# A tower over a compressed interaction network: another order of the loads on the DMA queue, and two semaphores for one

## The chip, the cores and the metric

The kernel runs on one core of one Trainium2 chip. The metric is the time of one execution on the device, in microseconds (us); lower is better. Times given for a kernel are the median of several executions, and beside it stands one execution that was taken with the hardware profiler.

## What is computed

The reference gathers, for each of 1024 batch rows, one row of 32 numbers from each of 32 tables. This gives e with shape (1024, 32 fields, 32 dims). Then come two layers of a compressed interaction network and a small dense tower:

```python
def _cin_forward(inputs, filters):
    x0 = inputs
    prev = inputs
    outs = []
    for W in filters:                       # (1, 32*32, 128), then (1, 32*128, 128)
        z = jnp.einsum('bhd,bmd->bhmd', x0, prev)
        b, h, m, d = z.shape
        z = z.reshape(b, h * m, d)
        cur = jax.nn.relu(jnp.einsum('bpd,pn->bnd', z, W[0]))
        prev = cur
        outs.append(cur)
    return jnp.sum(jnp.concatenate(outs, axis=1), axis=-1)      # (1024, 256)

h = jnp.concatenate([z, dense_ctx], axis=1)                     # z is the result above
h = jnp.maximum(h @ W_top1 + b_top1, 0.0)
h = jnp.maximum(h @ W_top2 + b_top2, 0.0)
y = h @ W_top3
```

All of it is float32.

## The kernel before

**Tiles.** The batch is cut into 8 blocks of 128 rows, and the 32 dims of each block into 8 groups of 4. One such group of 4 dims times 128 rows, 512 columns, is a tile; there are T = 64 of them, TPB = 8 to a block. In each tile the 16 pairs (at = 0 to 15) of the second layer are the frame into which all other work is set by hand-written positions.

**Second layer.** A pair is three matmuls into an A bank and three into a D bank of PSUM on PE (lines 953 to 955: the float32 product made out of high and low parts), four scalings of the A bank by ACT (line 540), and four operations of DVE that scale the D bank and add (line 815). POOL adds the pairs up (line 407). There are two A banks and three D banks, so PE can be ahead of ACT by no more than two pairs.

**First layer.** Its input is symmetric, so the products x[f] * x[f+s] are formed for shifts s from 1 to 16 only, and the squares are made apart. For tile t the kernel needs in SBUF, in the buffer xb[:, t % 2], five pieces of 128 x 512: the base (piece 0, four copies of the tile's 32 rows of x) and four rolled pieces (1 to 4), each with four shifted sets of these rows. `products` on DVE (line 717) multiplies the base with one rolled piece; ACT makes its high part (line 480), DVE its low part (line 722), and PE multiplies (lines 936 to 938). Tiles 0 and 1 are made on the chip. For every tile from 2 on, all five pieces are loaded from a buffer in DRAM, x_rows, by `load(t)` on the SP queue (lines 327 to 336): five DMAs of 256 KB.

**x_rows** is written block by block: PE transposes the gathered rows in tile 5 of the block before, at 8 and 11, ACT copies the halves out to x_t (line 450, the second at 12), and `write_x_rows(b)` on SP (line 318) writes them with eight DMAs. Every load that reads the new block waits for all of these (lines 333 and 341).

**Squares.** `load_four(n)` (lines 338 to 345) loads x of the four tiles 4n to 4n+3, one DMA of 256 KB into x_four. `square_four(n)` on ACT squares it twice (line 489 to z_bank, line 493 to sq_hi), in tile 4n-2 behind pair 7 (for n = 0: in tile 0, behind pair 3); DVE forms the low part sq_lo (line 735, `low_four`). ACT works in order: behind `square_four` stand the scalings of pair 8 and all that follows. `stack(t)` (lines 347 to 354) then takes one tile's 32 rows of these squares into z_stack with three DMAs of 64 KB, and PE's matmul of line 944, the last of the first layer for that tile, waits for them; it stands in tile t-1 behind pair 11.

**Who waits for the five pieces.** `base(t)` on ACT copies the base into x_bank (line 474) in tile t-2 behind pair 13. It waits for `loaded[t % 2]` to count all five DMAs. `products(t, 0)` follows on DVE in the same place, and `products(t, 1)` in tile t-1 behind pair 0; they wait for base(t) and for nothing of the DMAs.

**Order on the SP queue.** SP issues in program order and waits in order. The order is: write_x_rows(0), load_four(0), load(2), stack(1), and then for each t from 3 on (lines 370 to 378): stack(t-1); write_x_rows if t is a multiple of 8; load(t); load_four if t is a multiple of 4. load(t) waits until the low parts of tile t-1 are made (line 330; for t-1 = 6 that is tile 5, pair 8), since it writes over a buffer in use. For load_four(1), (3), (5) and so on x_rows was written long before; for load_four(2), (4), up to (14) write_x_rows stands right ahead of load(t) and load_four.

Of the kernel before, what the change touches and what calls it, by code (L numbers as in the profile page):

```python
# [36 lines left out]
CHUNKS = 4  # L37
# [36 lines left out]
def build_cin_tower(nc, dense_t, ids, tables, w0_pairs, w0_swapped, w0_last, w1, wt1, bt1, wt2, bt2, wt3, out):  # L74
    ctx = ExitStack()
    with ctx:
        def sb(name, shape, dt=F32):
            return ctx.enter_context(nc.sbuf_tensor(name, shape, dt))

        def sem(name):  # L80
            return ctx.enter_context(nc.semaphore(name))
# [13 lines left out]
        xb = sb("xb", [P, 2, CHUNKS + 1, C])  # L95
# [62 lines left out]
        def product_place(t, k):  # L158

            if t == 0:  # L160
                return spread_bank[0][k]
            if t == 1:
                return xb[:, 1, k + 1, :]
            return x_bank[:, :] if k == CHUNKS - 1 else z_bank[:, :]
# [34 lines left out]
        x_rows_out = sem("x_rows_out")  # L199
        four_in = sem("four_in")  # L200
        stacked = [sem("stacked0"), sem("stacked1")]
        loaded = [sem("loaded0"), sem("loaded1")]
        y_out = sem("y_out")
        ident_made = sem("ident_made")
        w0_summed = sem("w0_summed")
# [45 lines left out]
        def wait(eng, semaphore, value):  # L251

            if value > 0:
                eng.wait_ge(semaphore, value)
# [27 lines left out]
        def turns_in(t):  # L282
            return t % TPB == TURN_TILE and t // TPB + 1 < BT
# [7 lines left out]
        def kept(t):  # L291
            return len(KEEP_AT) * t // TPB + 1

        def loads_of(t):
            return 80 * (t // 2)

        block = ctx.enter_context(nc.Block())

        @block.sync
        def _(sp):  # L300
            sp.dma_start(ids_all[:, :, :], ids.rearrange("(t p) f -> p t f", p=P)).then_inc(ids_in, 16)
            sp.dma_start(w0_whole, w0_pairs.rearrange("p k n -> p (k n)")).then_inc(w0_in, 16)
            sp.dma_start(w0b, w0_swapped.rearrange("p k n -> p (k n)")).then_inc(w0_in, 16)
            sp.dma_start(w0c, w0_last).then_inc(w0_in, 16)
            sp.dma_start(w1_stage, w1.rearrange("(h m) n -> m h n", m=N)).then_inc(w1_in, 16)
            with nc.allow_non_contiguous_dma(reason="a few hundred biases and last weights"):
                sp.dma_start(wt3_sb[:, :], wt3.rearrange("(k p) n -> p (k n)", p=P)).then_inc(tower_in, 16)
                sp.dma_start(bt1_sb[:, :], bt1.rearrange("(k p) -> p k", p=P)).then_inc(tower_in, 16)
                sp.dma_start(bt2_sb[:, :], bt2.rearrange("(k p) -> p k", p=P)).then_inc(tower_in, 16)

            def write_x_rows(b):

                sp.wait_ge(turned_out, 2 * b + 2)
                for q in range(4):
                    for row, fields in ((0, F), (F, F // 2)):
                        dst = x_rows[row:row + fields, bass.ds(b * (TPB * C), TPB * C)].rearrange(
                            "(g q) (d b) -> q d g b", q=4, d=D)[q]
                        sp.dma_start(dst, x_t[D * q:D * (q + 1), 0:fields // 4, :]).then_inc(x_rows_out, 16)

            def rolls(first, copies, rows_apart, t):  # L320

                cols = x_rows[first:first + F, bass.ds(t * C, C)]
                whole = cols.ap if isinstance(cols.ap, list) else list(cols.ap)
                row, col = list(whole[0]), list(whole[1])
                return bass.AP(cols.tensor, cols.offset, [[rows_apart * row[0], copies], row, col])

            def load(t):

                par = t % 2
                sp.wait_ge(z_lo_ready, CHUNKS * (t - 1))  # L330
                if t == 2:
                    sp.wait_ge(squared, 2)
                sp.wait_ge(x_rows_out, 128 * (t // TPB + 1))
                sp.dma_start(xb[:, par, 0, :], rolls(0, 4, 0, t)).then_inc(loaded[par], 16)
                for k in range(CHUNKS):
                    sp.dma_start(xb[:, par, k + 1, :], rolls(4 * k + 1, 4, 1, t)).then_inc(loaded[par], 16)  # L336

            def load_four(n):

                wait(sp, four_squared, 2 * n)  # L340
                sp.wait_ge(x_rows_out, 128 * (FOUR * n // TPB + 1))
                cols = x_rows[0:F, bass.ds(FOUR * n * C, C)]
                row, col = (list(step) for step in cols.ap)
                sp.dma_start(x_four[:, :], bass.AP(cols.tensor, cols.offset, [[C, FOUR], row, col])).then_inc(
                    four_in, 16)

            def stack(t):

                par, rows = t % 2, slice(F * (t % FOUR), F * (t % FOUR + 1))
                sp.wait_ge(four_split, t // FOUR + 1)  # L350
                wait(sp, l1_done, t - 1)
                for q, part in enumerate((sq_hi, sq_lo, sq_hi)):
                    sp.dma_start(z_stack[F * q:F * (q + 1), par, :].bitcast(F32),
                                 part[rows, :].bitcast(F32)).then_inc(stacked[par], 16)

            write_x_rows(0)
            load_four(0)
            load(2)
            def load_weights():

                sp.wait_ge(d_added, PAIRS * (T - TPB))
                sp.wait_ge(e_ready, len(KEEP_AT) * BT)
                sp.wait_ge(turned, 2 * BT)
                sp.wait_ge(x_rows_out, 128 * BT)
                sp.dma_start(wt1_sb[:, :, :], wt1[0:2 * P, :].rearrange("(k p) n -> p k n", p=P)).then_inc(tower_in, 16)
                sp.dma_start(wt1_dense[:, :], wt1[2 * P:2 * P + DENSE, :]).then_inc(tower_in, 16)
                sp.dma_start(wt2_sb[:, :, :], wt2.rearrange("(k p) n -> p k n", p=P)).then_inc(tower_in, 16)

            stack(1)
            for t in range(3, T):  # L370
                stack(t - 1)
                if t % TPB == 0:
                    write_x_rows(t // TPB)
                load(t)
                if t % FOUR == 0:
                    load_four(t // FOUR)
                if t == WEIGHTS_WITH:
                    load_weights()
            stack(T - 1)

            sp.wait_ge(z_lo_ready, CHUNKS * T)
            sp.dma_start(dense_sb, dense_t).then_inc(dense_in, 16)
            sp.wait_ge(tower_out, 2 * (H1 // P + H2 // P + 1))
            sp.dma_start(out.rearrange("b n -> n b"), y_sb[:, :]).then_inc(y_out, 16)
            sp.wait_ge(y_out, 16)
# [48 lines left out]
        def _(act):  # L434
# [32 lines left out]

            def base(t):

                act.wait_ge(loaded[t % 2], loads_of(t))  # L470
                act.wait_ge(z_lo_ready, CHUNKS * t)
                if turns_in(t - 2):
                    act.wait_ge(turned_out, 2 * ((t - 2) // TPB + 2))
                nc.scalar.activation(x_bank[:, :], xb[:, t % 2, 0, :], ACT.Copy).then_inc(base_in_psum, 1)
# [57 lines left out]
            def tile(t):  # L532
                act.wait_ge(e_ready, kept(t))
                for at in range(PAIRS):
# [26 lines left out]
                    if t + 2 < T:  # L561
                        if at == BASE_AT:
                            base(t + 2)
                        if at == HI0_AT:
                            high_part(t + 2, 0)
# [110 lines left out]
        def _(dve):  # L676
# [23 lines left out]
            def products(t, k):  # L700

                if t < 2:
                    dve.wait_ge(base_in_sbuf, t + 1)
                    dve.wait_ge(spread, t * (CHUNKS + 1) + k + 2)
                    one, other = spread_bank[t][k], xb[:, t, 0, :]
                else:
                    dve.wait_ge(base_in_psum, t - 1)
                    one, other = x_bank[:, :], xb[:, t % 2, k + 1, :]
                    if k == CHUNKS - 1:
                        dve.wait_ge(z_ready, CHUNKS * t + k)  # L710
                    else:
                        dve.wait_ge(z_lo_ready, CHUNKS * t + k if k else CHUNKS * (t - 1) + CHUNKS - 1)
                        if k == 0:
                            wait(dve, combined, t - 2)
                            if t == 2:
                                dve.wait_ge(four_split, 1)
                nc.vector.tensor_tensor(product_place(t, k), one, other, ALU.mult).then_inc(z_ready, 1)  # L717
# [83 lines left out]
            def tile(t):  # L801
                dve.wait_ge(e_ready, kept(t))
                for at in range(PAIRS):
# [28 lines left out]
                    if t + 2 < T:  # L832
                        if at == Z0_AT:
                            products(t + 2, 0)
                        if at == LO0_AT:
                            low_product(t + 2, 0)
# [46 lines left out]
            for k in range(CHUNKS):  # L883
                products(0, k)
# [218 lines left out]
```

## Time and profile before

| | us |
|---|---|
| median of 3 executions | 1768.62 |
| lowest and highest | 1768.23, 1770.21 |
| the profiled execution, its own time | 1771.57 |
| span of the profiled execution | 1769.8 |
| PE busy in it | 1658.2 (94%) |
| DVE busy | 1546.3 (87%) |
| POOL busy | 1476.1 (83%) |
| ACT busy | 1426.1 (81%) |

The span goes from the first to the last instruction; the execution's own time is 1.8 us more. Engines are PE (matmul), PEld (its weight loads), DVE, ACT, POOL and SP, which issues DMAs here. In a timeline each row is: start in us from the span's start, us that it took, engine, line, operation, names and shapes, and in brackets how long the engine had been idle before and what ended that. Granted clock is the share of TensorE's full clock that it was given.

### The profile page before, as it was taken

How to read it: one execution, taken by the hardware profiler on the slowest of the kernel's cores; microseconds unless marked ns; L12 is line 12 of the kernel's file. 1: busy time of each engine (PE TensorE's matmuls, PEld its weight loads, DVE VectorE, ACT ScalarE, POOL GpSimd, SP SyncE). 2: the span in 40 equal slices, each digit the busy share in tenths (PEclk: the TensorE clock that was granted, in tenths of full speed). 3: DMA queues.
4: the chain of work that ended last, by engine and by line, in shares of the span. 5: the costliest groups of instructions: out<-in, count | busy, mean ns of one | idle time of the engine just before them, and what ended most of it. 6: DMA issues, size and time to landing. Idle time of an engine off the chain costs nothing.

```text
span 1769.8 us, 29355 instructions
## 1 busy us (share of the span) xinstructions
PE 1658.2 (94%) x7215; PEld 1357.6 (77%) x7215; DVE 1546.3 (87%) x4890; ACT 1426.1 (81%) x4731; POOL 1476.1 (83%) x1158
## 2 busy tenths in 40 slices
PE   1999989998999979999799998999989998999998
PEld 0788868887788868888688886888778886888875
DVE  1799979998899969999699997999879997999995
ACT  3788868887888868888688887888778887888895
POOL 7699879998699968999699987999879995777873
PEclk9999989999899989999899999999989999999999
DMA  3312222222212222221212222221221221122100
GB/s 75 95 55 69 65 68 71 75 63 67 68 57 69 71 63 69 69 69 50 86 55 67 75 58 75 72 69 60 71 68 58 73 71 61 67 92 64 48 3 1
DMA packets 78136, 114.19 MB, mean 65 GB/s; under 512 B 11689, under 2 KB 28617, under 8 KB 77962
## 3 DMA queue, kind: packets, MB, share of 16 engines
q1 hardware_dynamic: 69770, 108.08, 18.3%
q0 software_dynamic: 8192, 4.21, 2.7%
q8 instruction: 57, 0.93, 0.2%
q14 instruction: 117, 0.96, 0.2%
HBM read 93.57 MB, written 6.30 MB: 56 GB/s over the span
## 4 chain that ended last, share of the span: by engine, by line
PE 83%; DMA 7%; SPq 3%; DVE 2%; issue 2%; POOL 2%; ACT 2%; ACTq 0%; DVEq 0%
PE a_bank L953 12%; PE a_bank L954 12%; PE a_bank L955 12%; PE d_bank L953 12%; PE d_bank L955 12%; PE d_bank L954 12%; DMA x_four<-x_rows 6%; PE l_bank L936 3%; PE l_bank L937 3%; PE l_bank L938 3%; SPq L336 2%; POOL landing L403 2%; DVE mixed L815 1%; PE l_bank L944 1%; ACT scaled L540 1%
## 5 line engine op out<-in xcount | busy, mean ns | idle before, releaser
L540 ACT ACTIVATE scaled<-a_bank,e_ring 128x128 f32<-128x128 f32 x4096 | 1175.9, 391 | 222.7 <-PE a_bank L955 216.3
L815 DVE SCALAR_TENSOR_TENSOR mixed<-d_bank,e_ring,scaled 128x128 f32<-128x128 f32 x4096 | 1130.2, 340 | 98.8 <-ACT scaled L540 71.1
L407 POOL TENSOR_TENSOR pair<-mixed 128x512 f32<-128x512 f32 x512 | 659.7, 1304 | 192.7 <-DVE mixed L815 178.2
L953 PE MATMUL a_bank<-w1h,p_hi 128*128 128x512 f32 x1024 | 407.8, 398 | 62.0 <-ACT scaled L540 60.9
L954 PE MATMUL a_bank<-w1l,p_hi 128*128 128x512 f32 x1024 | 403.1, 394 | 0.0
L953 PE MATMUL d_bank<-w1h,p_hi 128*128 128x512 f32 x1024 | 402.4, 393 | 0.6 <-DVE mixed L815 0.6
L955 PE MATMUL a_bank<-w1h,p_lo 128*128 128x512 f32 x1024 | 402.7, 393 | 0.0
L955 PE MATMUL d_bank<-w1h,p_lo 128*128 128x512 f32 x1024 | 401.7, 392 | 0.0
L954 PE MATMUL d_bank<-w1l,p_hi 128*128 128x512 f32 x1024 | 401.6, 392 | 0.0
L407 POOL TENSOR_TENSOR a_sum<-pair 128x512 f32<-128x512 f32 x256 | 332.3, 1298 | 20.1
L403 POOL DMA_INDIRECT landing<-in_tbl,ids_all x256 | 245.5, 959 | 47.0 <-issue 14.5
L953 PEld LDWEIGHTS a_bank<-w1h,p_hi 128*128 128x128 f32 x1024 | 194.3, 190 | 111.3 <-ACT scaled L540 69.0
L953 PEld LDWEIGHTS d_bank<-w1h,p_hi 128*128 128x128 f32 x1024 | 194.4, 190 | 42.3 <-DVE mixed L815 1.1
L955 PEld LDWEIGHTS a_bank<-w1h,p_lo 128*128 128x128 f32 x1024 | 194.5, 190 | 41.4
L954 PEld LDWEIGHTS d_bank<-w1l,p_hi 128*128 128x128 f32 x1024 | 194.3, 190 | 41.1
L955 PEld LDWEIGHTS d_bank<-w1h,p_lo 128*128 128x128 f32 x1024 | 193.9, 189 | 40.9
L954 PEld LDWEIGHTS a_bank<-w1l,p_hi 128*128 128x128 f32 x1024 | 194.8, 190 | 38.6
L407 POOL TENSOR_TENSOR a_sum<-a_sum 128x1024 f32<-128x1024 f32 x64 | 154.5, 2414 | 1.9
L717 DVE TENSOR_TENSOR z_bank<-x_bank,xb 128x512 f32<-128x512 f32 x186 | 127.7, 687 | 0.0
L722 DVE TENSOR_TENSOR z_lo<-z_bank,z_hi 128x512 fp32r<-128x512 f32 x186 | 126.0, 678 | 0.0
L480 ACT ACTIVATE z_hi<-z_bank 128x512 fp32r<-128x512 f32 x186 | 116.8, 628 | 0.1
L936 PE MATMUL l_bank<-z_hi,w0h 128*128 128x512 f32 x256 | 100.5, 392 | 0.0
(185 smaller groups left out, 1129.2 us busy)
## 6 DMA issues: line engine op xcount, KB each, us to landing
xb<-x_rows SPq DMA_DIRECT2D x310, 256.0 KB
z_stack<-sq_hi SPq DMA_DIRECT2D x126, 64.0 KB, 4.8
landing<-in_tbl,ids_all POOLq DMA_INDIRECT x256, 4.7
x_rows<-x_t SPq DMA_DIRECT2D x32, 128.0 KB, 2.2
x_four<-x_rows SPq DMA_DIRECT2D x16, 256.0 KB
z_stack<-sq_lo SPq DMA_DIRECT2D x63, 64.0 KB, 2.7
x_rows<-x_t SPq DMA_DIRECT2D x32, 64.0 KB, 2.1
landing<-in_wt SPq DMA_DIRECT2D x1, 512.0 KB, 6.7
```

The source lines that it names most:

```text
L403: nc.gpsimd.indirect_dma_start(landing[b % 2][:, f, :], None, tables[f], bass.IndirectOffsetOnAxis(ap=ids_all[:, b, f:f + 1], axis=0)).the ...
L407: nc.gpsimd.tensor_tensor(out_, in0, in1, ALU.add).then_inc(pool_summed, 1)
L480: nc.scalar.activation(z_hi[:, k, :], product_place(t, k), ACT.Copy).then_inc(z_hi_ready, 1)
L540: last = nc.scalar.activation(scaled[:, at % (2 * HALF), h * N:(h + 1) * N], a_bank[a_no(t, at)][:, h, :], ACT.Copy, scale=e_ring[:, t % ( ...
L717: nc.vector.tensor_tensor(product_place(t, k), one, other, ALU.mult).then_inc(z_ready, 1)
L722: nc.vector.tensor_tensor(z_lo[:, k, :], product_place(t, k), z_hi[:, k, :].bitcast(F32), ALU.subtract).then_inc(z_lo_ready, 1)
L815: last = nc.vector.scalar_tensor_tensor(out=mixed[:, slot, cols], in0=d_bank[d_no(t, at)][:, h, :], scalar=e_ring[:, t % (2 * TPB), field: ...
L936: nc.tensor.matmul(l1_bank[:, :], w0h[:, k, :], z_hi[:, k, :], start=k == 0, stop=False)
L937: nc.tensor.matmul(l1_bank[:, :], w0l[:, k, :], z_hi[:, k, :], start=False, stop=False)
L953: nc.tensor.matmul(o, p_hi[:, par, cols], hi, start=True, stop=False)
L954: nc.tensor.matmul(o, p_hi[:, par, cols], lo, start=False, stop=False)
L955: return nc.tensor.matmul(o, p_lo[:, par, cols], hi, start=False, stop=True)
```

## The change

Three edits, all in the order of the SP queue and in its semaphores. No computation changes.

1. In the loop over t, load_four(t // 4) stands ahead of load(t) instead of behind it.
2. At the start, stack(1) stands ahead of load(2) instead of behind it.
3. The semaphores `loaded` are split: the base and rolled piece 1 count on `loaded_base`, rolled pieces 2 to 4 on `loaded_rest`. base(t) on ACT waits for the first two DMAs alone, and products(t, 1) on DVE has a new wait for the other three.

```diff
-        loaded = [sem("loaded0"), sem("loaded1")]
+        loaded_base = [sem("loaded_base0"), sem("loaded_base1")]
+        loaded_rest = [sem("loaded_rest0"), sem("loaded_rest1")]
...
-        def loads_of(t):
-            return 80 * (t // 2)
-
...
-                sp.dma_start(xb[:, par, 0, :], rolls(0, 4, 0, t)).then_inc(loaded[par], 16)
-                for k in range(CHUNKS):
-                    sp.dma_start(xb[:, par, k + 1, :], rolls(4 * k + 1, 4, 1, t)).then_inc(loaded[par], 16)
+                sp.dma_start(xb[:, par, 0, :], rolls(0, 4, 0, t)).then_inc(loaded_base[par], 16)
+                sp.dma_start(xb[:, par, 1, :], rolls(1, 4, 1, t)).then_inc(loaded_base[par], 16)
+                for k in range(1, CHUNKS):
+                    sp.dma_start(xb[:, par, k + 1, :], rolls(4 * k + 1, 4, 1, t)).then_inc(loaded_rest[par], 16)
...
             write_x_rows(0)
             load_four(0)
-            load(2)
...
             stack(1)
+            load(2)
             for t in range(3, T):
                 stack(t - 1)
                 if t % TPB == 0:
                     write_x_rows(t // TPB)
-                load(t)
                 if t % FOUR == 0:
                     load_four(t // FOUR)
+                load(t)
...
-                act.wait_ge(loaded[t % 2], loads_of(t))
+                act.wait_ge(loaded_base[t % 2], 32 * (t // 2))
...
                     one, other = x_bank[:, :], xb[:, t % 2, k + 1, :]
+                    if k == 1:
+                        dve.wait_ge(loaded_rest[t % 2], 16 * (CHUNKS - 1) * (t // 2))
```

## Rows read from the trace of the kernel before

**Rows 1.** The page, busy us, share of the span, instructions of each engine
```profile
PE 1658.2 (94%) x7215; PEld 1357.6 (77%) x7215; DVE 1546.3 (87%) x4890; ACT 1426.1 (81%) x4731; POOL 1476.1 (83%) x1158
```

**Rows 2.** Waits: engine line <- waited for: us in total, times, longest us
```profile
ACT z_bank L489 <- DMA x_four<-x_rows: 65.9, 8, 11.2
...
PE a_bank L953 <- ACT scaled L540: 60.9, 8, 10.5
```

**Rows 3.** Chain that ended last, two of the seven places: start, us, what
```profile
214.60 0.50 SPq L334
...
217.19 2.33 SPq L336
...
219.62 14.09 DMA x_four<-x_rows
...
234.78 1.13 ACT scaled L540 x4
235.91 0.04 issue
235.96 0.80 PE a_bank L953
236.75 0.43 PE a_bank L954
...
853.83 14.59 DMA x_four<-x_rows
```

**Rows 4.** Timeline of SP, at the same two places
```profile
209.09 3.84 SPq L318 DMA_DIRECT2D x_rows<-x_t  x8
214.51 0.59 SPq L334 DMA_DIRECT2D xb<-x_rows  x1
215.14 4.38 SPq L336 DMA_DIRECT2D xb<-x_rows  x4
219.62 2.44 SPq L344 DMA_DIRECT2D x_four<-x_rows  x1
235.63 0.57 SPq L353 DMA_DIRECT2D z_stack<-sq_hi  x1
...
848.68 0.59 SPq L334 DMA_DIRECT2D xb<-x_rows  x1
```

**Rows 5.** Windows from p_hi (L466) to p_hi; seven with the wait, then tile 10
```profile
core 0: us, PE busy (x) PEld busy (x) DVE busy (x) ACT busy (x) POOL busy (x), PEclk, DMA share, GB/s
207.96:243.69 35.73, 27.47 (x111) 21.74 (x110) 24.27 (x76) 24.32 (x80) 23.10 (x19) 0.86 0.28 83
417.78:454.67 36.89, 27.99 (x111) 22.17 (x110) 24.27 (x76) 24.35 (x80) 23.49 (x20) 0.86 0.28 82
628.72:666.33 37.61, 27.99 (x111) 22.12 (x110) 24.26 (x76) 24.33 (x80) 23.47 (x20) 0.86 0.28 81
840.42:878.46 38.04, 27.55 (x111) 21.82 (x110) 24.27 (x76) 24.34 (x79) 23.16 (x19) 0.87 0.26 79
1052.52:1087.33 34.81, 26.99 (x111) 21.41 (x110) 24.26 (x76) 24.32 (x80) 22.93 (x19) 0.90 0.30 85
1261.39:1297.56 36.17, 28.19 (x111) 22.29 (x110) 24.27 (x76) 24.44 (x79) 23.67 (x20) 0.86 0.29 84
1471.62:1506.71 35.09, 27.38 (x111) 21.70 (x110) 24.27 (x76) 24.32 (x79) 18.94 (x15) 0.90 0.27 83
317.93:342.66 24.73, 24.73 (x111) 20.47 (x110) 24.00 (x76) 21.86 (x75) 22.93 (x19) 1.00 0.23 72
```

**Rows 6.** Windows around the first of the seven waits, same columns; then all cores
```profile
230.11:240.35 10.24, 4.39 (x10) 3.47 (x11) 4.58 (x14) 5.97 (x18) 3.10 (x3) 0.50 0.19 52
240.35:250.60 10.25, 10.25 (x46) 8.43 (x45) 8.38 (x27) 9.35 (x32) 6.00 (x5) 1.00 0.34 111
...
core 0: 1769.8 us, clock 0.981
```

**Rows 7.** Timeline of SP, ACT, PE at the first load_four and stack(1)
```profile
58.50 0.69 SPq L344 DMA_DIRECT2D x_four<-x_rows  x1
59.32 0.53 SPq L334 DMA_DIRECT2D xb<-x_rows  x1
64.22 0.60 ACT L489 ACTIVATE z_bank<-x_four 128x512 f32<-128x512 f32 x1 [0.44 <-DMA x_four<-x_rows]
65.69 0.68 DVE L735 TENSOR_TENSOR sq_lo<-z_bank,sq_hi 128x512 fp32r<-128x512 f32 x1
66.84 1.06 SPq L353 DMA_DIRECT2D z_stack<-sq_hi  x1
...
79.51 0.50 PE L944 MATMUL l_bank<-z_stack,w_stack 96*128 96x512 f32 x1 [2.51 <-DMA z_stack<-sq_hi]
79.84 0.55 PE L953 MATMUL a_bank<-w1h,p_hi 128*128 128x512 f32 x1
80.19 0.63 PE L954 MATMUL a_bank<-w1l,p_hi 128*128 128x512 f32 x1
```

**Rows 8.** Timeline of ACT and DVE behind it; the window of tile 1
```profile
81.28 1.14 ACT L540 ACTIVATE scaled<-a_bank,e_ring 128x128 f32<-128x128 f32 x4 [4.22 <-PE a_bank L955]
84.70 0.62 ACT L474 ACTIVATE x_bank<-xb 128x512 f32<-128x512 f32 x1
90.36 0.69 DVE L717 TENSOR_TENSOR z_bank<-x_bank,xb 128x512 f32<-128x512 f32 x1
...
82.30:108.11 25.81, 25.81 (x113) 21.29 (x112) 23.67 (x75) 21.15 (x72) 19.55 (x16) 0.98 0.19 57
```

**Rows 9.** Timeline of ACT and DVE: idle before the squares, base and products of other tiles
```profile
233.73 0.60 ACT L489 ACTIVATE z_bank<-x_four 128x512 f32<-128x512 f32 x1 [8.93 <-DMA x_four<-x_rows]
868.43 0.60 ACT L489 ACTIVATE z_bank<-x_four 128x512 f32<-128x512 f32 x1 [11.16 <-DMA x_four<-x_rows]
...
319.40 0.66 ACT L474 ACTIVATE x_bank<-xb 128x512 f32<-128x512 f32 x1
334.24 0.62 ACT L489 ACTIVATE z_bank<-x_four 128x512 f32<-128x512 f32 x1
349.89 0.68 DVE L717 TENSOR_TENSOR z_bank<-x_bank,xb 128x512 f32<-128x512 f32 x1
```

**Rows 10.** DMA issues by the page: KB each, median us to landing
```profile
z_stack<-sq_hi SPq DMA_DIRECT2D x126, 64.0 KB, 4.8
```

## The prediction

> **What bounds the kernel now.** I read the page first: PE is busy 94% of the span, so it is the bound nearly everywhere, and DVE at 87% is next [rows 1]. Busy PE time can't be touched by an edit of the DMA order; what can be won is the 6% in which PE is idle, and time in which it is busy but slow. So the next view is the waits. Two lines in it stand out and are one event: ACT waited 65.9 us in 8 places for x_four to land, and PE waited 60.9 us in 8 places for a scaling of ACT [rows 2]. The chain of waits puts them in order [rows 3]: SP issues the five loads of a tile (lines 334, 336), behind them x_four; x_four lands 14.09 us after its issue; ACT, which does things in order, squares, scales pair 8, and only then PE goes on.
>
> Why only there? The timeline of SP shows it [rows 4]: x_rows of the next block is written at 209.09, its landing releases line 334 at 214.51, the five loads of tile 8 go out ahead of x_four at 219.62, and ACT wants x_four at 224.80 (the idle of 8.93 us ended at 233.73 [rows 9]). In tile 10, where x_rows is long there, ACT squares at 334.24 with no idle before it [rows 9]. The pattern has n = 2, 4, ... 14: seven places.
>
> **What one place costs.** The cleanest measure is the distance from one p_hi of ACT to the next, which is one tile whatever the engines do. An undisturbed tile takes 24.73 us, the seven with the wait 34.81 to 38.04 [rows 5]. Their sum is 254.34, less 7 x 24.73 = 173.11: **81.2 us** too much. PE's idle time explains 60.8 of it (60.9 less one small wait). The other 20.4 us, 2.9 a place, are slow matmuls: PE's granted clock is 0.50 (1.2 GHz) from 230.11 to 240.35 and 1.00 (2.4 GHz) after [rows 6], and right behind the wait matmuls start 0.43 us apart, not 0.23 [rows 3]. The clock had fallen while PE stood still; without the wait it has no reason to.
>
> Here a rule is to be weighed. The row says that a place costs 2.9 us beyond the idle time. The Trainium skill (TensorE: Matmul & The Clock Gate, section HAM oscillation — how this bites in real kernels) puts the penalty at the throttled time times one minus the granted share; by that the whole kernel would lose 33.6 us to it, and the sum below would be larger. I take the rows: in the low stretch of 10.24 us PE is busy for 4.39 only [rows 6], and a slow clock costs nothing while PE waits.
>
> **Edit 1, x_four ahead of the loads of a tile.** Two durations are needed. A 256 KB load with nothing ahead of it: x_four(0) is issued at 58.50 and squared at 64.22, after ACT had waited for it: 5.7 us [rows 7]. Six such transfers behind one another: issued from 214.51 on, the last landed at 219.62 + 14.09 = 233.71, so 19.2 us, and (19.2 - 5.7) / 5 = 2.7 us for each further one. The transfers are worked off in the order of issue; the change permutes them and adds none, nor any wait on SP.
>
> With the new order at tile 8: x_four lands at 214.51 + 5.7 = 220.2; ACT wants it at 224.80; 4.6 us to spare. At the worst of the seven (longest wait, 11.16 us) the first issue is at 848.68, landing at 854.4, wanted at 868.43 - 11.16 = 857.3: 2.9 to spare [rows 4, 9]. So the wait is gone in all seven, and 81.2 us with it, if nothing else is late.
>
> **What is late next.** The five pieces of tile 8 move one place back: base 222.9, rolled piece 1 at 225.6, the last at 233.7, just when x_four landed before. Taking rows of tile 10, base(t) on ACT comes 1.47 us behind a p_hi (319.40 against 317.93), products(t, 1) 7.23 behind the next (349.89 against 342.66) [rows 5, 9]. So base(8) is due at 207.96 + 24.73 + 1.47 = 234.2 and products(8, 1) at 207.96 + 24.73 + 7.23 = 239.9. **Edit 3** lets base wait for piece 1 only, 8.6 us early, and the rest is 6.2 us early. With one semaphore for all five it would be 0.5 early at tile 8 but late at the worst place: 853.83 + 14.59 = 868.4 against 840.42 + 26.2 = 866.6. So the split is worth 0 to 1.8 us a place beside edit 1, and nothing elsewhere, where a load has over a tile of time. At the worst place the rest has 872.4 - 868.4 = 4.0 us.
>
> Behind these, stack(8) no longer waits for late squares: it went out at 235.63 [rows 4], now some 9 us sooner, and load(9) behind it likewise; both queue behind load(8) and have a tile or more. For odd n x_four now goes out ahead of a wait on low parts, so sooner; nobody waits for it either way: 0. The new wait on DVE stands ahead of products(t, 1) and with it all of DVE's scalings of the tile; by the margins above it costs 0.
>
> **Is ACT able to hold 24.73 us?** These tiles also carry copies to e_ring, and ACT is busy 24.3 us in them against 21.86 in tile 10, DVE 24.27 against 24.00 [rows 5]. That fits in 24.73, barely. The rows of before don't show such a tile without the wait. Below: 0 lost, since the copies are spread (pairs 1, 4, 9, 10) and two A banks cushion them. Above: 1 us each, 7 in all, about the share of ACT's 2.87 us of idle in tile 10 that may be in the wrong place. I take 0, nearest to tile 10.
>
> **Edit 2, stack(1) ahead of load(2).** Before, PE waits 2.51 us at line 944 for stack(1), then goes on at 1.2 GHz [rows 7]. stack(1) can go when sq_lo is there, 66.37. With x_four landed, nothing is ahead of it; three issues of 0.6 us and a typical 4.8 us to landing [rows 10] give 72.4, due at 79.51 - 2.51 = 77.0. Gain: 2.51, plus 0.73 for the A bank that took 79.84 to 81.28 instead of 3 x 0.23 (ACT had waited for it [rows 8]), plus 25.81 - 24.73 = 1.08 in tile 1 [rows 5, 8]: **4.3 us**. The price: load(2), issued at 59.32 before, now starts at 68.2. Base 73.9, piece 1 76.6; base(2) is due at 84.70 - 3.2 = 81.5. The last piece 84.7; products(2, 1) is due at 90.36 - 4.3 = 86.1. Only 1.4 us to spare; DVE may wait 0 to 2 us. I take 0 and keep 2 for the range.
>
> **The sum**, against the profiled execution's own 1771.57: 81.2 + 4.3 = 85.5, so **1686.1 us**. That execution is 3.0 us above the median of 1768.62; if those 3 lie outside the waits, later executions come to 1683, and if inside, they vanish with them. Hence low 1683; high 1686.1 + 7 + 2 = 1695, taken as 1696.
>
> **Rivals.**
> (a) x_four is still late. The head of the queue has 2.9 to 4.6 us to spare on a 5.7 us estimate from one row. If a first load right behind the eight writes took 9 us, PE would stop about 1 us, in the worst places with the clock falling too (2.51 us of stop cost 1.8 in slow matmuls at stack(1)). At 3 us each it is 7 x 4.8 = 34 us given back: 1720. Against it: the loads of base, in the same place, feed tile 10's kind of tile without a wait. 4%.
> (b) Slower. The place is products(8, 1) on DVE, now the end of the queue. It gives the whole gain back if the last piece lands 6.2 + 11.6 = 17.8 us later than 233.7, for then every place loses more than the 11.6 it won; each further transfer would have to take 2.7 + 17.8 / 5 = 6.3 us. At 7 us each, 3.7 us a place are lost on top, 26 in all: 1793. Against it: total bytes and queue are unchanged, and six transfers took 19.2 and 19.7 us. 2%.
> (c) The change doesn't do what it says: x_four isn't delayed by its place but by the landing of x_rows. Then the time stays 1769. Against it: 19.2 us from issue of line 334, against 5.7 alone. 1%.
> (d) The low clock costs all that it withholds, (1 - 0.981) x 1769.8 = 33.6 us of the span [rows 6], and all of it comes back with the idle: 60.8 + 2.5 + 33.6 = 96.9, so 1674.7. Against it: [rows 5] already hold all that a tile costs. 2%. (This is the rule of the Trainium skill, TensorE: Matmul & The Clock Gate, named above, taken literally.)
> (e) Between: ACT or DVE can't hold these tiles at 24.73 and lose 2 us each, 1700. 5%.
>
> **How the numbers follow.** The forecast, 1683 to 1696, has 86%; (d) lies below, (a) and (e) above, (b) and (c) at or over the old time. The range takes in no rival, since it already holds more than 8 in 10. Some 0.2% (3.5 us) is what a measurement can tell from no change; faster by more: 0.86 + 0.04 + 0.02 + 0.05 = 0.97, less 0.01 for what I haven't thought of: 0.96. Same 0.02, with (c); slower 0.02, (b).
>
> **What the new profile would show.** The wait of ACT for x_four: from 65.9 us to under 1 (the one before the first square, 0.44, stays). p_hi to p_hi of the seven tiles: 24.7 to 25.7. Granted clock 1.00 from some 50 us to near the end. Line 944's wait of 2.51 gone. PE busy about 1635 (the slow matmuls gone) of a span of 1684. What would make me wrong: DVE line 717 waiting for xb, in tile 1 or in tile 7 of a block (edit 3's wait decides); ACT's idle of line 489 still there; or a tile of the seven at 27 us with no wait for a DMA, which would be ACT.

## The result, and the profile after

| | before | changed |
|---|---|---|
| median, us | 1768.72 (4 executions) | 1687.98 (4 executions) |
| lowest, highest | 1768.23, 1770.21 | 1687.90, 1688.17 |
| ratio, 95% interval | | 0.9542 (0.9526 to 0.9559) |
| span of the profiled execution | 1769.8 | 1686.1 |
| granted clock over the span | 0.981 | 1.000 |

The forecast was 1686.1 (1683 to 1696). The page of the changed kernel, busy us of each engine, answers to [rows 1]. PE's busy time fell by 21.2 us although it executes the same 7215 matmuls, and its share rose to 97%.

```profile
PE 1637.0 (97%) x7215; PEld 1343.0 (80%) x7215; DVE 1544.8 (92%) x4890; ACT 1428.1 (85%) x4731; POOL 1476.9 (88%) x1158
```

The chain that ended last, by engine and by line, had 7% of DMA and 3% of SP's issues before; almost nothing is left of either:

```profile
PE 94%; POOL 2%; DVE 1%; issue 1%; ACT 1%; DMA 1%; SPq 0%; ACTq 0%; DVEq 0%
```

Windows from p_hi (now L465) to p_hi, the same seven tiles as in [rows 5] and then tile 10:

```profile
core 0: us, PE busy (x) PEld busy (x) DVE busy (x) ACT busy (x) POOL busy (x), PEclk, DMA share, GB/s
202.60:227.74 25.14, 25.13 (x111) 20.33 (x110) 23.80 (x76) 24.17 (x79) 21.81 (x18) 1.00 0.36 104
401.80:426.95 25.15, 25.14 (x111) 20.34 (x110) 23.80 (x76) 24.18 (x80) 22.07 (x18) 1.00 0.37 100
601.00:626.12 25.12, 25.12 (x111) 20.33 (x110) 23.78 (x76) 24.14 (x79) 21.80 (x18) 1.00 0.36 97
800.17:825.32 25.15, 25.14 (x111) 20.34 (x110) 23.80 (x76) 24.17 (x79) 22.06 (x18) 1.00 0.37 100
999.38:1024.52 25.14, 25.13 (x111) 20.33 (x110) 23.80 (x76) 24.18 (x79) 22.06 (x18) 1.00 0.37 106
1198.57:1223.72 25.15, 25.14 (x111) 20.34 (x110) 23.72 (x76) 24.29 (x79) 21.75 (x18) 1.00 0.38 105
1397.79:1422.91 25.12, 25.12 (x111) 20.32 (x110) 23.77 (x76) 24.16 (x79) 18.20 (x15) 1.00 0.34 103
301.94:326.68 24.74, 24.74 (x111) 20.47 (x110) 24.00 (x76) 21.93 (x75) 22.98 (x19) 1.00 0.21 61
```

The seven sum to 175.97 us, 254.34 before: 78.4 us less. They are even among themselves (25.12 to 25.15 us; before, 34.81 to 38.04). Timeline of SP around tile 8 (x_four ahead now, against [rows 4]), and of ACT at the squares of the first and of the formerly worst place, with no idle in brackets (against [rows 9]):

```profile
203.72 3.88 SPq L316 DMA_DIRECT2D x_rows<-x_t  x8
209.13 0.59 SPq L343 DMA_DIRECT2D x_four<-x_rows  x1
209.82 0.57 SPq L332 DMA_DIRECT2D xb<-x_rows  x1
...
219.33 0.62 ACT L488 ACTIVATE z_bank<-x_four 128x512 f32<-128x512 f32 x1
...
816.91 0.62 ACT L488 ACTIVATE z_bank<-x_four 128x512 f32<-128x512 f32 x1
```

The trace also records each update of a DMA's semaphore; the last one of a load is its landing. In us from the span's start, at tile 8 (these are read from the trace's records of the semaphores; the views print a landing only where somebody waited for it). The last row has the times at which the readers start: ACT's squares, base(8), and products(8, 1), which waits for pieces 2 to 4.

| | first issue | x_four | base | piece 1 | piece 2 | piece 3 | piece 4 |
|---|---|---|---|---|---|---|---|
| before | 214.51 | 233.71 | 220.45 | 223.08 | 225.70 | 228.55 | 231.25 |
| changed | 209.13 | 214.66 | 217.56 | 220.15 | 223.02 | 225.80 | 228.38 |
| changed, read at | | 219.33 | 229.22 | | 234.98 | | |

The loads land one by one in the order of issue, 2.5 to 2.9 us apart, in both kernels. In the changed one x_four lands 5.5 us after its issue and 4.7 us before ACT squares it.

And the start, tiles 0 and 1, against the 26.34 us from 55.96 to 82.30 of before and the last of [rows 8]:

```profile
54.42:78.03 23.61, 21.98 (x98) 17.75 (x97) 20.32 (x59) 19.59 (x63) 17.97 (x16) 1.00 0.36 87
78.03:102.76 24.73, 24.73 (x111) 20.46 (x110) 23.39 (x75) 20.99 (x73) 22.25 (x18) 1.00 0.31 108
```

Both together are 3.8 us shorter. One more difference has nothing to do with the change: the first p_hi starts at 54.42 instead of 55.96, 1.5 us (more on it in the last section). 78.4 + 3.8 + 1.5 = 83.7, the difference of the two spans.

### The profile page after: what moved, and what is told of

Same layout as the page of the kernel before. It is cut to its first block, busy times and chain, and to the rows that moved or that the text cites. A ratio compares the mean times of both kernels' runs of the same rounds, so it can differ in the third digit from the quotient of the medians.

```text
span 1686.1 us, 29355 instructions
## 1 busy us (share of the span) xinstructions
PE 1637.0 (97%) x7215; PEld 1343.0 (80%) x7215; DVE 1544.8 (92%) x4890; ACT 1428.1 (85%) x4731; POOL 1476.9 (88%) x1158
## 4 chain that ended last, share of the span: by engine, by line
PE 94%; POOL 2%; DVE 1%; issue 1%; ACT 1%; DMA 1%; SPq 0%; ACTq 0%; DVEq 0%
PE a_bank L954 14%; PE a_bank L955 14%; PE a_bank L956 14%; PE d_bank L954 13%; PE d_bank L956 13%; PE d_bank L955 13%; PE l_bank L937 3%; PE l_bank L939 3%; PE l_bank L938 3%; POOL landing L402 2%; PE l_bank L945 1%; DVE mixed L816 1%; DMA x_four<-x_rows 0%; DVE w1l L876 0%; PE z_bank L1054 0%
## 5 line engine op out<-in xcount | busy, mean ns | idle before, releaser
L954 PE MATMUL a_bank<-w1h,p_hi 128*128 128x512 f32 x1024 | 402.6, 393 | 1.9 <-ACT p_hi L465 1.0
L955 PE MATMUL a_bank<-w1l,p_hi 128*128 128x512 f32 x1024 | 398.9, 390 | 0.0
```

The costliest lines, as they stand in the source:

```text
L954: nc.tensor.matmul(o, p_hi[:, par, cols], hi, start=True, stop=False)
L955: nc.tensor.matmul(o, p_hi[:, par, cols], lo, start=False, stop=False)
```

## The experiments

My theory at this point: nearly everything is x_four's place on the queue (edit 1); edit 2 wins some 4 us at the start; edit 3 is a small insurance. The rivals: the split of the semaphores is what frees ACT; or the limit has only moved to the pieces of load(t), now last on the queue. The first four kernels take the edits apart.

**Edit 1 alone.**

```diff
                 if t % TPB == 0:
                     write_x_rows(t // TPB)
-                load(t)
                 if t % FOUR == 0:
                     load_four(t // FOUR)
+                load(t)
```

> Edit 1 alone (x_four ahead of a tile's loads), one semaphore for all five pieces. My theory: the seven waits for x_four go (81.2 us less the 2.9 us by which these seven tiles are longer than 24.73 us in the changed kernel), base(t) may wait 0 to 2 us a place for the fifth piece, and the wait at stack(1) stays with its 3.8 us. Time 1691 to 1698. Rival (the split of the semaphores does the work): the wait moves from x_four to base in full, time above 1750.

Measured: 1693.9 us, ratio 0.9577 (0.9561 to 0.9593). The seven windows are 25.15 each as in the changed kernel, so the waits for x_four are gone without the split. The waits of this kernel (who waited for what: us, times, longest) hold the two leftovers that were expected:

```profile
PE l_bank L944 <- DMA z_stack<-sq_hi: 2.5, 1, 2.5
ACT x_bank L474 <- DMA xb<-x_rows: 1.3, 2, 0.8
```

base(t) was late in two places by up to 0.8 us. The start costs 52.7 us in tiles 0 and 1 instead of 48.3.

**Edit 2 alone.**

```diff
             load_four(0)
-            load(2)
...
             stack(1)
+            load(2)
```

> Edit 2 alone (stack(1) ahead of load(2)). Theory: 3.8 to 4.3 us less than before, 1764 to 1765, with the seven waits for x_four as before; since these waits differ by some 3 us from one execution to another, the verdict is to be read at tiles 0 and 1 of the profile: p_hi to p_hi 23.6 and 24.73 us. Rival (the time at the start is won by the split): no difference from before, 1768.7.

Measured: 1772.6 us, ratio 1.0019 (1.0009 to 1.0030): 0.2% slower, not faster. Both theory and rival missed. Windows of tiles 0 and 1:

```profile
54.51:78.31 23.80, 21.99 (x98) 17.74 (x97) 20.32 (x59) 19.59 (x62) 18.17 (x16) 1.00 0.36 86
78.31:110.22 31.91, 27.56 (x111) 22.24 (x110) 24.14 (x75) 21.20 (x72) 23.23 (x19) 0.89 0.24 77
```

The wait for stack(1) is gone (tile 0 is as short as forecast), but tile 1 takes 31.91 us. The waits name the cause:

```profile
ACT x_bank L474 <- DMA xb<-x_rows: 4.6, 1, 4.6
```

With one semaphore base(2) waits for all five pieces of a load that now starts 8 us later. I had left that out of this expectation, though it stood in the next one.

**Edits 1 and 2, one semaphore.**

> Edits 1 and 2, one semaphore for all five pieces. Theory: the changed kernel's 1688.0 plus what base(t) waits for the fifth piece, 0 to 2 us in each of seven places, and at tile 2 some 84.7 - 80 = 4 us for the last piece (base(2) is due about 80 there): 1690 to 1705. Rival (the split is worth nothing): 1688.0.

Measured: 1697.65 us, ratio 0.9593 (0.9577 to 0.9609), 9.7 above the changed kernel's 1687.98. Here base(2) waits 4.59 us (4 were expected). From the timelines of ACT and PE, and the window of tile 1:

```profile
84.63 0.60 ACT L474 ACTIVATE x_bank<-xb 128x512 f32<-128x512 f32 x1 [4.59 <-DMA xb<-x_rows]
...
86.43 0.77 PE L953 MATMUL a_bank<-w1h,p_hi 128*128 128x512 f32 x1 [4.35 <-ACT scaled L540]
...
78.39:110.62 32.23, 27.88 (x111) 22.46 (x110) 24.14 (x75) 21.21 (x73) 23.26 (x19) 0.89 0.26 84
```

So a wait of 4.6 us cost 32.23 - 24.73 = 7.5 us: PE stood for 4.35, and then ran on with a granted clock that is 0.89 over the window. The split is worth 7.5 us at tile 2 and, in this profile, 1.3 in other tiles.

**Edit 3 alone** (the semaphores and waits of the change, the order of before).

> Edit 3 alone (two semaphores, old order). Theory: base(t) never waited in the old order, since ACT stood at x_four behind all five pieces; so no change, 1767 to 1771. Rival (the split sets ACT free): over 5 us faster.

Measured: 1768.75 us, ratio 0.9998 (0.9989 to 1.0008). No difference, and the waits are those of before:

```profile
ACT z_bank L488 <- DMA x_four<-x_rows: 65.2, 8, 10.5
```

This excludes the rival that the split frees ACT.

**Edits 1 and 3, the start as before.**

> Edits 1 and 3 without edit 2: the order of before at the start (load(2) ahead of stack(1)), two semaphores. Theory: the wait of some 2 us at line 944's matmul and the slow matmuls behind it come back, tiles 0 and 1 together 50.5 to 52.2 us against 48.3 in the changed kernel, nothing else: 1690 to 1692. Rival (with the split the order at the start does not matter): 1688.0.

Measured: 1690.25 us (1690.05 to 1692.21), ratio 0.9560 (0.9547 to 0.9573). Tiles 0 and 1 take 25.92 and 24.73 us, 50.65 together, against 48.34. Edit 2 is thus worth 2.3 us, provided that the split comes with it. Here PE stood for 2.07 us at the matmul that waits for stack(1), and the granted clock stayed at 1.00. With edit 1 alone PE stood for 2.46 us there, the clock fell, and tiles 0 and 1 took 52.7 us. Why the one stop is shorter than the other is not shown.

The next three test the step on which the forecast rested: transfers on SP's queue are worked off in order, some 2.7 us for each 256 KB, and each consumer has a certain time to spare.

**x_four third**, behind the base and piece 1.

```diff
                 sp.dma_start(xb[:, par, 1, :], rolls(1, 4, 1, t)).then_inc(loaded_base[par], 16)
+                if t > FOUR and t % FOUR == 0:
+                    load_four(t // FOUR)
                 for k in range(1, CHUNKS):
```

(The call of it in the loop over t is left for t = 4 alone.)

> As the changed kernel, but x_four goes out third, behind the base and piece 1 of the tile and ahead of pieces 2 to 4. Theory (transfers are worked off in order, 2.7 us for each): x_four lands 5.4 us later than in the changed kernel, 0.8 us late for ACT at the first place and 2.5 at the worst; ACT waits 5 to 15 us in all, PE loses no more than that and its clock stays at 1.00; 1692 to 1702. Rival (x_four is late only behind all five): 1688.0.

Measured: 1697.62 us, ratio 0.9590 (0.9575 to 0.9604). The first of the seven waits, from ACT's timeline, and the sum of all (the first load_four's 1.1 us is in it):

```profile
220.57 0.60 ACT L490 ACTIVATE z_bank<-x_four 128x512 f32<-128x512 f32 x1 [1.17 <-DMA x_four<-x_rows]
...
ACT z_bank L490 <- DMA x_four<-x_rows: 11.6, 8, 2.9
```

1.2 us late at the first place (0.8 expected), 2.9 at the worst (2.5 expected). By the trace's landings, the base landed at 215.32 there, piece 1 at 217.92 and x_four at 220.55: two steps of 2.6 us, so the 0.4 us too much lies in the first load of the queue, 6.1 us after its issue. One part missed: the clock did not stay at full rate everywhere. Windows of tiles 6, 22 and 30:

```profile
202.56:228.75 26.19, 25.69 (x111) 20.29 (x110) 23.72 (x76) 24.04 (x80) 22.19 (x18) 1.00 0.36 102
604.09:632.92 28.83, 27.03 (x111) 21.40 (x110) 24.27 (x76) 24.34 (x80) 23.25 (x19) 0.94 0.34 99
806.97:834.83 27.86, 25.68 (x111) 20.28 (x110) 23.72 (x76) 24.02 (x79) 22.08 (x18) 1.00 0.33 97
```

In tile 6, 1.2 us of waiting cost 26.19 - 25.14 = 1.05 us. In tile 22, 2.5 us cost 3.7: PE had stood for 1.80 us, and then the granted clock fell. In tile 30 the wait was longer, 2.9 us, and PE stood for 2.19 us, but the clock stayed at 1.00 and it cost only 2.7. So the extra does not come with the length of the wait, but with the clock, which fell in one place of the seven.

**Two and four spare loads** of 256 KB between x_four and the five pieces. They go into a buffer that nobody reads; the rest is the changed kernel.

```diff
+                if t % TPB == 0:
+                    wait(sp, spare_in, 16 * 2 * (t // TPB - 1))
+                    for s in range(2):
+                        sp.dma_start(spare[:, s, :], rolls(4 * s + 1, 4, 1, t)).then_inc(spare_in, 16)
                 load(t)
```

> As the changed kernel, with two further 256 KB loads into a buffer that nobody reads, between x_four and the five pieces, in the seven tiles behind a write of x_rows. Theory: all five pieces land 5.4 us later; base and piece 1 have 8.6 us to spare, the rest 6.2 (4.0 at the worst place); so waits of 0 to 1.4 us in few places, 1688 to 1693. Rival (the pieces of load(t) are already at their limit): over 5 us a place, above 1723.

Measured: 1688.84 us, ratio 0.9542 (0.9528 to 0.9557). That is 0.9 us above 1687.98, but the changed kernel itself, measured once more below, came to 1688.92; the times don't show that the two transfers cost anything. Only one window (tile 23, 25.06 us) is more than 0.1 us longer than it was.

> As before with four further loads: the pieces land 10.8 us later. Theory: base is 2.2 us late (4.4 at the worst place), the rest 4.6 (6.8); each place loses 4.6 to 7 us and perhaps 1 to 3 more in slow matmuls: 1720 to 1758. Rival (the queue hides it, as pieces 2 to 4 are wanted much later): below 1700.

Measured: 1723.08 us, ratio 0.9737 (0.9722 to 0.9752). Its waits:

```profile
ACT x_bank L480 <- DMA xb<-x_rows: 14.6, 7, 3.8
...
DVE z_bank L725 <- issue: 17.7, 7, 3.0
...
232.05 0.60 ACT L480 ACTIVATE x_bank<-xb 128x512 f32<-128x512 f32 x1 [1.60 <-DMA xb<-x_rows]
...
240.40 0.70 DVE L725 TENSOR_TENSOR z_bank<-x_bank,xb 128x512 f32<-128x512 f32 x1 [2.79 <-issue]
```

At the first place base(8) is late by 1.6 us (2.2 expected) and products(8, 1), the only place of the new wait, by 2.8 more, 4.4 in all (4.6 expected). At the worst place base(t) is 3.8 late (4.4 expected). The view names no releaser for the second wait, but the landings do: the last piece landed at 240.32, and DVE went on at 240.40. The places lost 3.1 to 5.6 us (28.6 - 24.73 = 3.9 at the first), less than the 4.6 to 7 and more that were expected: at the first place PE stood for 3.3 us only, while the last piece was 4.4 us late. So between two and four further transfers the last pieces become the bound. That is rival (b) of the prediction, made on purpose; even so it reached only 35 of the 81 us.

The last question was the 0.42 us by which the seven windows exceed 24.73 us; my first guess was wrong.

**ACT's copies to e_ring moved** from behind pairs 9 and 10 to 6 and 9: `KEEP_AT = (1, 4, 6, 9)`.

> As the changed kernel, with ACT's last two copies to e_ring in tile 6 of each block moved from behind pairs 9 and 10 to behind pairs 6 and 9 (constant KEEP_AT). Theory: the seven tiles take 25.15 us instead of 24.73 because ACT has the squares and two copies within four pairs; moved, they take 24.73 to 24.85, 1685.1 to 1686. Rival (it is DVE or the sum of ACT's work in the tile): 25.15 stays, 1688.0.

Measured: 1688.40 us (1687.85 to 1689.22), ratio 0.9538 (0.9525 to 0.9551); the windows stay at 25.13 to 25.15. That theory falls. The idle rows of the changed kernel's weight loads put the loss at the other end of the window, where ACT copies x_t behind pair 12 of tile 5, right behind p_hi:

```profile
203.07 0.63 ACT L449 ACTIVATE x_t<-x_bank 128x512 f32<-128x512 f32 x1
203.55 1.19 ACT L539 ACTIVATE scaled<-a_bank,e_ring 128x128 f32<-128x128 f32 x4
204.55 0.68 ACT L473 ACTIVATE x_bank<-xb 128x512 f32<-128x512 f32 x1
...
204.79 0.19 PEld L954 LDWEIGHTS a_bank<-w1h,p_hi 128*128 128x128 f32 x1 [0.25 <-ACT scaled L539]
206.40 0.19 PEld L954 LDWEIGHTS a_bank<-w1h,p_hi 128*128 128x128 f32 x1 [0.40 <-issue]
```

**The turn of a block moved up one pair.**

```diff
-TURN_TILE, TURN_AT, TURN_OUT_AT = TPB - 3, (8, 11), (10, 12)
+TURN_TILE, TURN_AT, TURN_OUT_AT = TPB - 3, (8, 10), (10, 11)
```

> As the changed kernel, with PE's second transposes of a block from behind pair 11 to behind pair 10 and ACT's copy to x_t (x_rows' source) from behind pair 12, next to p_hi, to behind pair 11. Theory: the 0.42 us by which the seven windows exceed 24.73 are this copy standing in a row with p_hi, pair 13 and base(t); moved, they take 24.73 to 24.8 and the time is 1685 to 1686. x_rows is also written some 1.5 us sooner. Rival (the copy costs the same anywhere, or it now stands in a row with the ReLU behind pair 11): windows together as long as before, 1687.5 to 1689.

Measured: 1685.99 us (1685.18 to 1687.07), ratio 0.9531 (0.9518 to 0.9544). All seven windows are 24.73 or 24.74. To settle a difference of 2 us it was run once more beside the changed kernel, on one chip.

> The changed kernel as it is, on the same chip as the next run. Both theories: 1687.5 to 1689.

> The kernel with the turn moved, beside the changed kernel on one chip. Theory (2.9 us less in the seven windows, minus up to 1.5 us where a clock phase at the start or in the tower falls badly): 1.5 to 3 us below the run beside it. Rival (the difference seen was between chips): within 1 us of it.

Measured: 1688.92 us (1687.33 to 1689.56) for the changed kernel, 1686.69 (1686.25 to 1687.30) with the turn moved: 2.2 us less. The windows of tile 6 and, below it, of tile 5 in the latter:

```profile
203.74:228.48 24.74, 24.74 (x111) 20.48 (x110) 23.67 (x76) 23.70 (x79) 21.68 (x18) 1.00 0.38 108
178.03:203.74 25.71, 25.71 (x119) 21.25 (x118) 23.45 (x75) 22.05 (x74) 23.90 (x20) 1.00 0.18 55
```

Tile 5 grows by some 0.06 us and tile 6 loses 0.41. The edit moves PE's transposes too, but these stand ahead of p_hi in both versions; of the two, only ACT's copy leaves the window of tile 6. This version is faster than both kernels.

## Why the prediction was right

The direction, the mechanism and the size were right: 1686.1 against 1687.98, within the range. That it came within 1.9 us is in part luck. The forecast gain of 85.5 us was counted from one execution of 1771.57 us; between the medians the gain is 1768.72 - 1687.98 = 80.7. And between the two profiled executions the parts were forecast 3.3 us too large, which 1.5 us at the first p_hi, unrelated to the change, half made up. By its steps:

- **The seven waits.** Forecast 81.2 us, measured 78.4. The term was mis-sized by 2.9 us in the step "an undisturbed tile takes 24.73 us": these tiles hold 0.42 us more that has nothing to do with x_four, and it remains. The question "is ACT able to hold 24.73 us" had been put at the right tile but answered with 0 for the wrong reason. The trouble is not the squares and the e_ring copies (moving these changed nothing) but the x_t copy beside p_hi at the start of the window (moving this removed it).
- **Idle and slow matmuls.** PE's busy time fell by 21.2 us, and the text had taken 20.4 for the seven places and 1.8 for the start. In the changed kernel the granted clock is 1.00 in every window shown. So here the rows were the better guide than the rule of the Trainium skill (TensorE: Matmul & The Clock Gate, HAM oscillation), which would have given 33.6.
- **x_four's landing.** Forecast 5.7 us after issue and 4.6 to spare. The landings show 5.5 us and 4.7 to spare at the first place, and 3.5 to spare at the worst one (813.43 to 816.91; 2.9 forecast). The steps between loads are 2.5 to 2.9 us at tile 8 (2.7 forecast).
- **The time to spare of the five pieces.** Forecast 8.6 and 6.2 us at the first place; the landings give 9.1 and 6.6. Two further transfers fitted in, four did not, and at the first place the lateness was 0.6 and 0.2 us below what the margins gave.
- **Edit 3.** "0 to 1.8 us a place beside edit 1, and nothing elsewhere": in the seven places the runs show 1.3 us in all. "Nothing elsewhere" was wrong: at tile 2, together with edit 2, it is worth 7.5 us, the largest thing it does. The text had the numbers (piece 5 at 84.7, base(2) due at 81.5) but did not draw the conclusion, and the expectation for edit 2 alone failed on it.
- **Edit 2.** Forecast 4.3 us, measured 3.8 in tiles 0 and 1 between the two profiled executions. Against the kernel with edits 1 and 3 it is 2.3: there the 2.1 us of waiting at the matmul behind stack(1) left the clock at 1.00 and tile 1 at 24.73 us, so the slow matmuls were not part of it. The feared wait of products(2, 1) did not come.
- **The median against the profiled execution.** 1771.57 was 3 us above the median of before, and the text left open where these 3 lay. No second trace of the same kernel is there to say. But the kernel with edit 3 alone, which is as fast as before, has a profiled span 5.7 us shorter: 2.5 of these in the seven windows (251.8 in all), 1.7 in tiles 0 and 1, and 1.5 at the first p_hi. So such differences lie both in the waits and outside them.

The sum of the parts: 81.2 + 4.3 = 85.5 forecast; 78.4 + 3.8 + 1.5 = 83.7 measured, where the 1.5 at the first p_hi was forecast by nobody.

What is shown and what is argued: that the order causes the gain is shown by edit 1 alone. That transfers pass one by one in the order of issue is shown by their landings in both kernels, and by the lateness at three queue positions. A reason why a 256 KB load takes as long as 2.7 us is offered by the Trainium skill (DMA: Bandwidth & Descriptors, Why a DMA increments its semaphore by 16 and not by 1): a DMA issued by SP is spread over the largest number of DMA engines, up to 16, that divides the slowest dimension on both sides. These loads begin with a dimension of four copies, so it would be four engines. The trace agrees: while these loads run in the kernel before (220 to 226 us), the DMA share is 0.26 of the 16 engines at 101 GB/s, and each load updates its semaphore five times, where a write of x_rows does so 16 times. No run here changed the shape of a load, so what another shape would bring was not tested.

## What to carry to other kernels

Where a few transfers are released together by one event, write down for each when its first reader wants it and sort the queue by that, not by the order in which the code thinks of them. Here a permutation of six transfers was worth 76 us of 1770, and it took nothing away from anyone, since the last of them was wanted 15 us later than the first. Split a semaphore where one reader needs part of the transfers: alone it brought nothing, but the two reorderings without it are 9.7 us slower than with it. And price a long stop of PE higher than its length: the matmuls behind it can be slow too, as they were in all seven places of before.

## What the runs showed that was not expected

- The cost of a wait is not proportional to it, and not even sure to grow with it. Waits of ACT of 1.2 us cost 1.05, 2.9 us cost 2.7, but 2.5 us cost 3.7, 4.6 us cost 7.5, and 8.9 us cost 35.73 - 25.14 = 10.6. In the last three the granted clock fell, in the first two it did not. What decides between 2.5 and 2.9 us was not tested.
- The first p_hi starts at 54.3 to 54.6 us in some profiled executions and at 55.7 to 56.0 in others, with the same kernel too (54.42 and 55.87 for the changed one). In the profile of before the transposes ahead of it ran at half the pace of those in the profile after:

```profile
47.02 1.06 PE L922 MATMUL d_bank<-ident,xb 128*128 128x128 f32 x4
...
46.20 0.60 PE L923 MATMUL d_bank<-ident,xb 128*128 128x128 f32 x4
```

  The views print a granted clock of 1.00 for both, but only because they print 1.00 where there is no record. The first record of the clock starts at 49.20 us in the profile of before and at 44.34 in the one after, and there the matmuls become fast. In all profiles with an early first p_hi it starts at 42.4 to 44.8, in those with a late one at 48.8 or later (one of these has no record). The stretch from the last p_hi to the end shows two values also, 64.4 and 66.0 us; the three profiles with 66.0 are those in which the clock fell to 0.50 there, for 3.4 us. Differences of 1.5 us between single executions of this kernel mean nothing, therefore.
- An edit that is right by itself can lose: stack(1) ahead of load(2) cost 2.7 us against the kernel before (1772.6 against 1769.9 on that chip) and wins 2.3 once the base has a semaphore of its own.
